# Scatters tied tile by tile and three rank groups behind the engines, and the four one-hots of a rank group made by one tensor_tensor

**Profiler page.** How to read it: one execution, slowest core, us unless ns; L and a number is a source line. 1 busy time by engine, 2 the same in 40 slices (tenths; PEclk the granted TensorE clock), 3 DMA queues, 4 the chain that set the end, 5 groups by cost and what they waited for, 6 DMA issues and landing times.

```text
span 6564.8 us, 88590 instructions
## 1 busy us (share of the span) xinstructions
PE 5720.0 (87%) x28673; PEld 2820.0 (43%) x28807; DVE 3487.1 (53%) x14291; ACT 1434.1 (22%) x2862; POOL 4778.4 (73%) x4959
## 2 busy tenths in 40 slices
PE   4588888787875877775999999999999999999999
PEld 1243343333332444443444544444454444445444
DVE  8698888778775666665444454422222222222222
ACT  2144343333432222222222222200000000000000
POOL 6777777677777777775777677777777777777775
PEclk9999999999997777777999999999999999999999
DMA  7499999999997444445888888888888889888886
GB/s 267 97 248 248 248 250 248 244 248 249 250 247 173 122 121 119 120 118 156 239 257 254 238 256 252 252 266 256 251 249 249 258 249 274 246 250 246 255 246 191
DMA packets 1390704, 1478.16 MB, mean 225 GB/s; under 512 B 818695, under 2 KB 1131926, under 8 KB 1390246
## 3 DMA queue, kind: packets, MB, share of 16 engines
q1 hardware_dynamic: 1177750, 1123.36, 61.9%
q0 software_dynamic: 212496, 349.08, 20.7%
HBM read 1024.47 MB, written 280.48 MB: 199 GB/s over the span
## 4 chain that ended last, share of the span: by engine, by line
PE 54%; POOL 6%; issue 3%; DMA 3%; DVE 1%; ACT 1%; SPq 0%; DVEq 0%; ACTq 0%
PE ps L2708 36%; PE ps L2678 7%; POOL BIG L2773 6%; PE ps L2641 2%; PE ps L2590 2%; PE ps L2551 1%; PE ps L2652 1%; PE ps L2653 1%; PE ps L2552 1%; DMA RECL<-rec_q 1%; DMA MS<-counts 1%; DVE BIG L2024 1%; PE ps L2553 1%; PE ps L2657 0%; DMA HP<-h_dense 0%
## 5 line engine op out<-in xcount | busy, mean ns | idle before, releaser
L2791 POOL DMA_INDIRECT GL<-h_gathered,IDXA x2646 | 2563.1, 969 | 914.9 <-issue 769.8
L2708 PE MATMUL ps<-MS,HP 128*128 128x512 bf16 (+1 forms) x11700 | 2706.4, 376 | 30.8 <-DMA MS<-counts 18.4
L2758 POOL DMA_INDIRECT rec_q<-BIG x1563 | 1502.3, 961 | 591.1 <-issue 459.3
L2708 PEld LDWEIGHTS ps<-MS,HP 128*128 128x128 bf16 x11700 | 1131.6, 98 | 1254.2 <-issue 106.3
L2493 PE MATMUL ps<-MT,XPS 128*128 128x512 bf16 x3781 | 1100.6, 401 | 118.9 <-ACT MT L2271 40.1
L2271 ACT CAST MT<-ps 128x512 bf16<-128x512 f32 x1274 | 671.6, 597 | 1154.9 <-DMA BIG<-MT 907.0
L2773 POOL DMA_INDIRECT BIG<-x_parts,SRCq x739 | 708.0, 958 | 227.0 <-issue 218.8
L2479 PE MATMUL ps<-BIG 128*128 128x512 bf16 x1181 | 474.9, 402 | 273.4 <-ACT MT L2271 117.5
L2099 DVE TENSOR_REDUCE ROW<-ps 128x128 f32<-128x384 f32 x294 | 162.2, 552 | 954.2 <-PE ps L2678 954.2
L2678 PE MATMUL ps<-GL,SL 128*128 128x384 bf16 (+1 forms) x2646 | 593.9, 334 | 26.1 <-issue 26.1
L2493 PEld LDWEIGHTS ps<-MT,XPS 128*128 128x128 bf16 x3822 | 387.8, 102 | 511.1 <-issue 115.7
(11 more groups left out here) (225 smaller groups left out, 4791.4 us busy)
## 6 DMA issues: line engine op xcount, KB each, us to landing
MS<-counts SPq DMA_DIRECT2D x936, 512.0 KB
counts<-BIG SPq DMA_DIRECT2D x312, 512.0 KB
XPS<-x_parts SPq DMA_DIRECT2D x168, 384.0 KB
GL<-h_gathered,IDXA POOLq DMA_INDIRECT x2646
rec_q<-BIG POOLq DMA_INDIRECT x1563
rec_q<-BIG SPq DMA_DIRECT2D x44, 490.0 KB, 10.7
HTI<-h_cols SPq DMA_DIRECT2D x72, 256.0 KB, 6.5
RECL<-rec_q SPq DMA_DIRECT2D x24, 520.0 KB, 6.5
```

The lines of the kernel that those rows point to most:

```text
L2708: got = t.matmul(bank[:, 0:w].rearrange("p (b c) -> p b c", c=P), HP[:, d, part, :], MS[:, i % MR, 0:x.nb, d % MB, :], start=d + part == 0 ...
L2758: g.indirect_dma_start(out=RAd, out_offset=bass.IndirectOffsetOnAxis(ap=POSI[:, c:c + 1], axis=0), in_=RECA[q % 3][:, c - a, :], in_offset ...
L2791: g.indirect_dma_start(out=GL[:, r % LR, i, 0:3 * P], out_offset=None, in_=HGd[lay], in_offset=bass.IndirectOffsetOnAxis(ap=IDXA[:, a + i: ...
```

**Starting point.**

| | before |
|---|---|
| median of 3 runs | 6564.3 us |
| profiled execution, its own time | 6566.61 us |
| profiled execution, span of the trace | 6564.8 us |
| PE busy | 5720.0 us (87%) |
| VectorE (DVE) busy | 3487.1 us (53%) |
| ScalarE (ACT) busy | 1434.1 us (22%) |
| GpSimd (POOL) busy | 4778.4 us (73%) |
| first scatter starts, last scatter starts | 22.9 us, 2098.0 us |
| last one-hot of a rank group starts | 2033.3 us |

**Computes.**

```python
# x: (12500, 128), src/dst: (200000,), edge_attr_16: (200000, 16), edge_type_9: (200000,)
# layer 0: gated recurrent unit on summed messages
msg = h[src] @ W_msg.T + b_msg + edge_embed[edge_type]
messages = segment_sum(msg, dst)
x = layernorm(x + gru_cell(messages, h))
# layers 1 to 3, with self loops added to the edges
ee = edge_attr @ enc_w + enc_b
h = x[dst]  # joined to ee: added in the first layer, concatenated in the others
agg = segment_sum(concat([h, ee]), src)
h = relu(batchnorm(agg @ w1 + b1)) @ w2 + b2
...
x = layernorm(x + h)
```

**Change tried.**

`rank_onehot` makes the one-hots of a group's four tiles with one `tensor_tensor` of 128x392 in place of four `tensor_scalar` of 128x98. `ranked_beside`, which says for how many rank products the scatter of a tile waits, is changed from window 3 on: it is reckoned for each tile and not for each four, and asks for up to four products more (three groups ahead of the proportional place, where it was one behind; two in window 22 and none in window 23).

```diff
 PIECES = pieces()
+RANKS_LEAD = 3
+LEAD_FROM = 3
 
 def ranked_beside(x, tile):
 
     w = x.w if x.b < x.w.n else WIN[x.w.q + 1]
-    return x.w.g0 + x.b // GT + (tile - x.first) // GT * w.groups // 16 - 1
+    if x.w.q < LEAD_FROM:
+        return x.w.g0 + x.b // GT + (tile - x.first) // GT * w.groups // 16 - 1
+    return min(NG, w.g0 + (tile - x.first) * w.groups // 64 + min(RANKS_LEAD, 2 * (23 - x.w.q)))
@@ rank_onehot
             if g >= 3:
                 v.wait_ge(rank.sem, g - 2)
-            for c in range(GT):
-                at = GT * i + c
-                got = v.tensor_scalar(OH[g % 3][:, c, :], IOTM[:, :, 0:NB // 7], KEY[w.q % 2][:, at:at + 1], None, ALU.is_equal)
-            got.then_inc(*hot.inc())
+            key = KEY[w.q % 2][:, GT * i:GT * i + GT]
+            v.tensor_tensor(OH[g % 3][:, :, :].rearrange("p c (a b) -> p c a b", a=7),
+                            key.unsqueeze(2).unsqueeze(3).broadcast_to([P, GT, 7, NB // 7]),
+                            IOTM[:, :, 0:NB // 7].unsqueeze(1).broadcast_to([P, GT, 7, NB // 7]), ALU.is_equal).then_inc(*hot.inc())
@@ quick_gpsimd
                 for c in range(x.first, x.end):
-                    if q < 24 and (c - x.first) % GT == 0 and ranked_beside(x, c) > x.w.g0 + x.b // GT:
+                    if q < 24 and ranked_beside(x, c) > (x.w.g0 + x.b // GT if c == x.first else ranked_beside(x, c - 1)):
                         g.wait_ge(prod.sem, ranked_beside(x, c))
```

**Forecast.** The sorting stage was taken to be paced by the DMA and ended by GpSimd's last scatter. 15 us gained from VectorE's relief and 6 us lost to lag made -9 us: 6,556 us, range 6,515 to 6,590.

**After the run.** The edit hardly moved the run time (+0.17%).

The kernel after takes 6578.5 us (median of 36 runs) against 6568.8 us before (36 runs): ratio 1.0017, 95% interval 1.0011 to 1.0022, so 7 to 14 us slower, about 11. (The ratio goes by fast runs alone; one of the 36 before took 8183.4 us.)

A forecast was written before the change was run, and what follows sets the result against it.

The forecast's parts named there:

- The last scatter ends the stage: Sorting stage, first 2,100 us: GpSimd sets its end, as the next stage's first work waits for the last scatter.
- The pace is the DMA's and not VectorE's: Sorting stage: a window took about 86 us whether VectorE was busy 143 or 128 of 164 us; DMA stood at 1.10.
- A tenth of the freed time, 15 us, comes through: Sorting stage: of 130 to 220 us of VectorE freed by the one-hots, 0.5 to 1 us a window is gained.
- the way to the slow side: Transposes not served faster, held-back scatters 20 us further behind at the end: 6,590 us; chance of slower 0.17.
- Nothing changes for GpSimd but the ties: GpSimd's scatters, 961 ns each: the new ties spread them over the window's end but remove no work.
- The lag at the end costs 6 us: Window 22's last scatters wait for window 24's first product; window 23 starts some 5 us after its places: +6 us.

**Why the prediction was wrong.**

The forecast was 6,556 us, 8 us under the 6564.3 us known then: 15 us gained by VectorE's relief and 6 us lost by the scatters' lag at the end. The kernel became about 11 us slower (6578.5 against 6568.8 us, the medians of the later runs). In the forecast's terms: the 15 us were 0, the 6 us were 5.7, and 4.2 us of a third term were not in the sum.

**The main cause.** The change puts two delays on the path that ends the sorting stage and shortens nothing there. The first: a scatter of GpSimd that begins while the new one-hot tensor_tensor is under way takes longer than the 0.96 us that it took beside the small tensor_scalar ones. In windows 0 to 2 there were 20 such scatters, of 1.28 us on average; they make the last scatter before the units of the matrix of counts 4.5 us later, and the first transpose starts at 282.5 and not 278.3 us. The second: the new ties hold back the last four scatters of window 22 until window 24's first rank product, so that window 23's scatters begin 6.0 us after their places are ready and not 0.3. 4.2 and 5.7 us make 9.9 of the 11 us. With both taken out (tensor_scalar in windows 0 to 4, old ties from window 18 on) the kernel took 6568.1 us, 3.6 us over before in the medians (ratio 1.0003, 0.9994 to 1.0012), while the unchanged kernel after took 6580.3 on the same chip, 15.8 us over (ratio 1.002, 1.0011 to 1.0029). The scatters lengthened later (1.09 us on average, 220 of them from 200 us on) were in both kernels for the most part, and cost nothing that these runs can tell.

**The last scatter ends the stage: right.** The next stage waits for it; in ten traces the kernel ended 4460 to 4468 us after the last scatter had started, whatever the change.

**The pace is the DMA's and not VectorE's: right.** 42.6 MB of stores added beside the units, with no work for the compute engines, cost 109 us (ratio 1.0166), at an unchanged DMA share of 1.1. VectorE's load fell by 90 us, and no pace came of it. Whether the 16 DMA engines or SyncE's queue, which issues the transfers, is the limit stays open: the added stores took 140 us of that queue too. The Trainium skill ("DMA: Bandwidth & Descriptors", "Latency and other measured facts") gives 261 GB/s for DMA transposes with a non-contiguous middle dimension. No run here tests that number: the stage moved 248 GB/s in all, and its transposes, one block of 512 KB in some 5.4 us, were about 95 of them.

**A tenth of the freed time, 15 us, comes through: the step that failed.** It was no reading of a row but a guess between nothing and everything. With the DMA side as the limit the term had to be 0, and nothing of it was seen: with the new one-hots alone the kernel took 6569.3 us, 5 us less to 7 us more than before, which leaves a gain of 15 us out. The forecast had also named the way to the slow side, that the transposes would not be served faster, but with it a further 20 us of lag at the end, which did not come. The 15 us were also reckoned from too large a saving: four one-hots at 254 ns each were taken as 1.02 us, but their pipelined run took 0.77 us; the page before said so, as the 340.3 us that VectorE was busy with them are 0.77 in each of 443 groups, each instruction beginning before the one ahead of it is recorded as done. So one tensor_tensor of 558 ns saves 0.21 us a group, 94 us in 443 groups (measured: 90.6), and not 130 to 220. By the Trainium skill ("VectorE: DVE Perf Modes", "Why `tensor_tensor` can't do 2×_2P or 4×") the two-port modes are closed to tensor_tensor, as the second operand takes the second read port. The traces fit this: from 392 to 512 elements a row a tensor_tensor grew from 558 to 681 ns, one element a nanosecond, and a tensor_scalar from 132 to 516 elements grew from 273 to 473 ns, close to two.

**Nothing changes for GpSimd but the ties: the other step that failed.** The forecast held a scatter to be 0.96 us whatever VectorE does, and so put the new one-hot's effect on it at nothing; it was 4.2 us. The trace before could have warned: 14 scatters of its first 200 us took 1.13 to 1.74 us; nine of them began beside the subtraction of two SBUF tensors that splits x, one beside the subtraction that makes `DREL`, two beside a tensor_scalar and a copy over 1,400 to 1,563 elements, and only the first two beside a one-hot. The Trainium skill ("GPSIMD Engine Reference", "8. Key points") says that GpSimd shares its SBUF interfaces with VectorE and contends with its instructions in a two-port mode or with two SBUF inputs. The trace agrees for two SBUF inputs: the product, a tensor_tensor of the same size that reads one operand from PSUM, lengthened none of the 92 scatters of the kernel after that began beside it alone (0.96 us at most), and the one-hot did. Of tensor_scalar the trace shows both: beside the long one over 1,563 elements (0.97 us) a scatter took 1.38 us, while from 200 us on the 213 scatters begun beside the small one-hots took 0.958 us on average; which mode either ran in no run here shows.

**The lag at the end costs 6 us: right.** It was foreseen as some 5 us after the places and 6 in the sum, and was 6.0, 5.7 more than before. With the ties of windows 20 to 22 set to six groups (they were three, three and two) the wait became 42 us, and the kernel took 6609.1 us, 45 us over before; so it counts in full.

**What stays open.** Neither cost by itself was shown in the total: the new one-hots alone gave 1.0001 (0.9992 to 1.001), the new ties alone 1.0003 (0.9994 to 1.0012), and each interval takes in both 0 and 5 us. They were shown in the traces, and together in the total. With both taken out, the interval of -4 to +8 us leaves room for some microseconds lost in the middle of the stage as well, though the traces of the unchanged kernel after show none there. Why the middle of the stage takes anything from 1694 to 1711 us from one execution to the next was not looked for.

**What to carry to other kernels.**

Find out what sets the pace before counting an engine's freed time as a gain: an engine that is 87% busy in one part of a stage and 78% in another at the same pace is not it, and the term for its relief is zero, not a tenth. When VectorE's work is rewritten beside GpSimd's indirect DMAs, count the SBUF operands: a form with two can be shorter and still lengthen what GpSimd does, where small ones with a single tensor operand didn't. Look first at where GpSimd's work is waited for: here the lengthening showed as lost time in the first 270 us alone. Waits that spread a queue's work over idle gaps must run out early enough before the end for the queue to catch up; what is left of the lag at the last hand-over is paid in full.

**What the runs showed of the hardware.**

An indirect DMA on GpSimd was lengthened if a VectorE instruction with two SBUF inputs was under way when it began (mean 1.09 us of 220 from 200 us on, up to 1.4); where that instruction began within the scatter, it stayed at 0.958 us (238 cases), and the instruction wasn't lengthened either: the 295 one-hots that began within a scatter took 0.558 us, the other 148 0.559. The scatter was the longer the more of that instruction was still to come: with under 0.1 us left 0.96 us (14 cases in the kernel after), with 0.15 to 0.20 us 1.02 (70), with 0.35 to 0.40 us 1.21 (36); four that began within 0.01 us of its start weren't lengthened. Four tensor_scalar of 128x98 in a row took 0.77 us, less than four times their recorded 254 ns, since each begins before the one ahead of it is recorded as done. The issue of a DMA transpose held SyncE's queue for 1.90 us the first time, after 7 us in which the queue had issued nothing, and for 4.29 us on average in the full stage. And DMA engines at a share of 1.1 and 248 GB/s still took 42.6 MB more at 391 GB/s: a full share isn't yet a full rate in bytes.
